# Adding 1e-5 to variances column by column, an attention layer's extra key kept inside its weight tile, and SBUF operands shifted to multiples of 128 bytes

**Profile.** How to read it: one execution, slowest core, us unless ns; L and a number is a source line. 1 busy time by engine, 2 the same in 40 slices (tenths; PEclk the granted TensorE clock), 3 DMA queues, 4 the chain that set the end, 5 groups by cost and what they waited for, 6 DMA issues and landing times.

```text
span 1060.7 us, 20845 instructions
## 1 busy us (share of the span) xinstructions
PE 1032.2 (97%) x8080; PEld 917.0 (86%) x8080; DVE 714.9 (67%) x1086; ACT 596.2 (56%) x1311; POOL 601.7 (57%) x627
## 2 busy tenths in 40 slices
PE   8999999999999999999999999999998999989988
PEld 7787888878888999999988999999998888778877
DVE  6987888899366565565567655665654378988751
ACT  6988788878633333223344223333226499999963
POOL 6874557465654344343287333553525689999860
PEclk9999999999999999999999999999999999999999
DMA  9200001000112222211130101110100000000000
GB/s 339 98 2 1 2 1 41 2 1 2 51 60 80 80 81 66 74 40 62 41 102 12 50 21 40 41 40 22 30 1 1 1 1 1 2 1 2 11 11 21
DMA packets 33786, 40.71 MB, mean 38 GB/s; under 512 B 2111, under 2 KB 31257, under 8 KB 32025
## 3 DMA queue, kind: packets, MB, share of 16 engines
q1 hardware_dynamic: 33689, 39.38, 11.4%
HBM read 38.32 MB, written 1.05 MB: 37 GB/s over the span
## 4 chain that ended last, share of the span: by engine, by line
PE 74%; POOL 8%; DVE 8%; ACT 5%; issue 5%; POOLq 0%; DVEq 0%; ACTq 0%
PE psum L789 14%; PE psum L683 9%; PE psum L671 8%; PE psum L803 7%; PE psum L849 7%; PE psum L709 5%; PE psum L837 5%; PE psum L817 4%; PE psum L602 4%; PE psum L699 3%; PE psum L724 2%; POOL C tile L1565 2%; PE psum L826 2%; PE psum L656 2%; ACT C tile L1364 2%
## 5 line engine op out<-in xcount | busy, mean ns | idle before, releaser
L1658 POOL TENSOR_TENSOR B tile<-B tile,B rec 128x1024 f32<-128x1024 f32 x32 | 60.8, 1899 | 204.2 <-DVE B rec L1150 204.2
L1571 POOL TENSOR_TENSOR A tile<-A tile,outer rec 128x1024 f32<-128x1024 f32 x48 | 90.7, 1897 | 74.7 <-DVE outer rec L1039 74.7
L1426 ACT ACTIVATE B own<-B max 128x8 f32<-128x8 f32 x32 | 6.7, 209 | 163.9 <-DVE B tile L1137 163.9
L1364 ACT ACTIVATE A tile<-A tile,outer min 128x128 f32<-128x128 f32 (+1 forms) x256 | 92.3, 452 | 6.1 <-DVE outer min L1032 6.0
L1282 ACT ACTIVATE B kT<-psum,B bcol 128x1024 f32<-128x1024 f32 x32 | 35.7, 1117 | 91.6 <-PE psum L789 91.6
L1364 ACT ACTIVATE C tile<-C tile,outer min 128x128 f32<-128x128 f32 x256 | 78.0, 402 | 2.1 <-DVE outer min L1032 2.1
L1178 DVE TENSOR_TENSOR x_all<-x_all,psum 128x512 f32<-128x512 f32 x64 | 42.6, 685 | 54.3 <-PE psum L849 54.3
L803 PE MATMUL psum<-B v hi,B cT hi 128*128 128x256 f32 x256 | 74.1, 289 | 0.3 <-ACT B kT L1282 0.3
L803 PE MATMUL psum<-B v hi,B cT lo 128*128 128x256 f32 x256 | 72.4, 283 | 0.0
L803 PE MATMUL psum<-B v lo,B cT hi 128*128 128x256 f32 x256 | 72.4, 283 | 0.0
L930 DVE TENSOR_SCALAR B qT<-psum,B bcol 128x1024 f32<-128x1024 f32 x32 | 41.1, 1283 | 43.3 <-PE psum L789 43.3
(11 more groups left out here) (240 smaller groups left out, 3362.4 us busy)
## 6 DMA issues: line engine op xcount, KB each, us to landing
weights<-in_weights_c SPq DMA_DIRECT2D x6, 1024.0 KB, 6.6
raw<-in_wq SPq DMA_DIRECT2D x32, 128.0 KB, 2.6
raw<-in_wk SPq DMA_DIRECT2D x32, 128.0 KB, 3.0
raw<-in_wv SPq DMA_DIRECT2D x16, 256.0 KB, 2.8
raw<-in_wo SPq DMA_DIRECT2D x16, 256.0 KB, 2.8
weights<-in_weights_a SPq DMA_DIRECT2D x1, 3072.0 KB, 21.7
weights<-in_weights_a SPq DMA_DIRECT2D x1, 2048.0 KB, 11.2
wide<-in_bias_v SPq DMA_DIRECT2D x2, 1024.0 KB, 11.5
```

The costliest lines, as they stand in the source:

```text
L1364: i = act.activation(of_head, of_head, ACT.Exp, bias=part.min[:, u % 4, h:h + 1], scale=-1.0)
L1571: pool.tensor_tensor(tile(u, ly.nk), tile(u, ly.nk), part.rec[:, u % 4, 0:ly.per].unsqueeze(2).to_broadcast([P, ly.per, ly.nk]), ALU.mult) ...
L1658: pool.tensor_tensor(tv, tv, m.brec[:, h, :].unsqueeze(2).to_broadcast([P, B, S]), ALU.mult).then_inc(s["normalised"].sem, s["normalised"] ...
```

**Starting point.**

- time, median of 3: 1059.0 us
- the profiled execution's own time: 1061.92 us
- its span: 1060.7 us
- TensorE busy (matmul): 1032.2 us, 97%
- VectorE busy: 714.9 us, 67%
- ScalarE busy: 596.2 us, 56%
- GpSimd busy: 601.7 us, 57%
- mean granted TensorE clock: 0.997
- chain that ended last: PE, POOL, DVE, ACT, issue: 74%, 8%, 8%, 5%, 5%

**Computes.**

```python
def _layer_norm(x, scale, offset):
    mu, var = jnp.mean(x, axis=-1, keepdims=True), jnp.var(x, axis=-1, keepdims=True)
    return (x - mu) * jax.lax.rsqrt(var + 1e-5) * scale + offset      # layer 1: RMS norm with 1e-6

def _cross_attention(q_in, kv_in, ...):                    # H = 16, K = 128
    qh, kh, vh = ...                                       # (b, 128, H, K) each
    kh = jnp.concatenate([kh, broadcast(bias_k)], axis=1)  # the layer's own key: key 128
    vh = jnp.concatenate([vh, broadcast(bias_v)], axis=1)
    logits = jnp.einsum('bqhk,bthk->bhqt', qh, kh) / scale
    weights = jax.nn.softmax(logits, axis=-1)              # over 129 keys
    ctx = jnp.einsum('bhqt,bthk->bqhk', weights, vh).reshape(b, q_len, H * K)
    return ctx @ wo + bo
```

**Change tried.** It does three things.

- Epsilon: where one VectorE instruction added epsilon to the variances of a stream's two batches, now one instruction for each batch does (the RMS norm of layer 1 takes two for each).
- The own key: each batch's part of the weight tile is 129 columns wide instead of 128. ScalarE writes relu(maximum) into column 128 as soon as the maximum is there, the exponentials then cover 1032 columns, the sum covers 129 keys, and the instruction that added the own key's share is gone, with its semaphore. The division and the transposes leave column 128 out.
- Places in SBUF: unused tiles of 24 and 8 columns and a pad of 8 columns in each weight tile of stage B shift what is allocated behind them; the small tile of the own key is gone.

```diff
+        sb("space", [P, 24])
...
-        self.bmax, self.own, self.sum, self.brec = (sb("B " + n, [P, 2, B]) for n in ("max", "own", "sum", "rec"))
+        self.bmax, self.sum, self.brec = (sb("B " + n, [P, 2, B]) for n in ("max", "sum", "rec"))
...
+        sb("more space", [P, 8])
...
-            self.btiles = [s2(f"tile{k}", [P, B * S]) for k in range(2)]
+            self.btiles = [s2(f"tile{k}", [P, B * (S + 1) + 8])[:, 0:B * (S + 1)] for k in range(2)]
...
-                i = pe.transpose(bank(4 + n)[:, k * P:(k + 1) * P], m.btiles[h][:, (4 * n + k) * P:(4 * n + k + 1) * P], m.ident[:, :])
+                i = pe.transpose(bank(4 + n)[:, k * P:(k + 1) * P], m.btiles[h][:, (4 * n + k) * (S + 1):(4 * n + k) * (S + 1) + S], m.ident[:, :])
...
             if rms:
-                dve.tensor_tensor(ve, mean, mean, ALU.mult).then_inc(s["stats_made"].sem, s["stats_made"].mark((event, "sq")))
-                dve.wait_ge(s["stats_made"].sem, s["stats_made"].at((event, "sq")))
-                i = dve.scalar_tensor_tensor(out=ve, in0=ve, scalar=1e-6, in1=var, op0=ALU.add, op1=ALU.add)
-            else:
-                i = dve.tensor_scalar(ve, var, 1e-5, None, ALU.add)
+                for b in range(SB):
+                    dve.tensor_scalar(ve[:, b:b + 1], mean[:, b:b + 1], mean[:, b:b + 1], var[:, b:b + 1], ALU.mult, ALU.add).then_inc(
+                        s["stats_made"].sem, s["stats_made"].mark((event, b, "sq")))
+                dve.wait_ge(s["stats_made"].sem, s["stats_made"].at((event, SB - 1, "sq")))
+                var = ve
+            for b in range(SB):
+                i = dve.tensor_scalar(ve[:, b:b + 1], var[:, b:b + 1], 1e-6 if rms else 1e-5, None, ALU.add)
...
-        dve.scalar_tensor_tensor(out=total, in0=m.own[:, h, :], scalar=1.0, in1=total, op0=ALU.min, op1=ALU.add).then_inc(s["total_made"].sem, s["total_made"].mark(event))
-        dve.wait_ge(s["total_made"].sem, s["total_made"].at(event))
...
+        act.wait_ge(s["max_made"].sem, s["max_made"].at((j, turn, h)))
+        if last:
+            act.wait_ge(s["summed"].sem, s["summed"].at((*last, h)))
+
+        own = m.btiles[h][:, :].rearrange("p (b k) -> p b k", k=S + 1)[:, :, S]
+        act.activation(own, m.bmax[:, h, :], ACT.Relu).then_inc(s["own_made"].sem, s["own_made"].mark((j, turn, h)))
+        act.wait_ge(s["own_made"].sem, s["own_made"].at((j, turn, h)))
         act.wait_ge(s["bshifted"].sem, s["bshifted"].at((j, turn, h)))
-        if last:
-            act.wait_ge(s["total_made"].sem, s["total_made"].at((*last, h)))
-        act.activation(m.own[:, h, :], m.bmax[:, h, :], ACT.Exp, scale=-1.0).then_inc(s["own_made"].sem, s["own_made"].mark((j, turn, h)))
         act.activation(m.btiles[h][:, :], m.btiles[h][:, :], ACT.Exp, scale=-1.0).then_inc(s["exp_made"].sem, s["exp_made"].mark((j, turn, h)))
```

More of the change, by code:

```diff
@@ L123 @@
     "pool_done", "hi_made", "lo_made", "lo_made_pool", "whi_made", "wlo_made", "bias_copied", "bias_v_copied", "bv_made",
-    "bq_drained", "bk_drained", "bv_drained", "bshifted", "own_made", "summed", "total_made", "normalised", "ot_hi", "ot_lo", "o_projected",
+    "bq_drained", "bk_drained", "bv_drained", "bshifted", "own_made", "summed", "normalised", "ot_hi", "ot_lo", "o_projected",
     "o_added", "x_biased",
@@ L1114, in next_stats @@
         dve.wait_ge(s["stats_made"].sem, s["stats_made"].at(("N", k, SB - 1, "mv")))
-        dve.tensor_scalar(m.nve[k][:, :], m.nmv[k][:, :, 1], 1e-5, None, ALU.add).then_inc(s["ve_made"].sem, s["ve_made"].mark(("N", k)))
+        for b in range(SB):
+            i = dve.tensor_scalar(m.nve[k][:, b:b + 1], m.nmv[k][:, b, 1:2], 1e-5, None, ALU.add)
+        i.then_inc(s["ve_made"].sem, s["ve_made"].mark(("N", k)))
     def queries_of(j, head):
@@ L1127, in exponentials @@
         sc = m.psum[:, 2 * h:2 * h + 2, :].rearrange("p a (b k) -> p (a b) k", k=S)
-        tv = m.btiles[h][:, :].rearrange("p (b k) -> p b k", k=S)
+        tv = m.btiles[h][:, :].rearrange("p (b k) -> p b k", k=S + 1)[:, :, 0:S]
         dve.wait_ge(s["scored"].sem, s["scored"].at(event))
@@ L1141, in divide_by_sum @@
         event, total, last = (j, turn, h), m.sum[:, h, :], earlier((j, turn), TURNS)
-        tv = m.btiles[h][:, :].rearrange("p (b k) -> p b k", k=S)
+        tv = m.btiles[h][:, :].rearrange("p (b k) -> p b k", k=S + 1)
         dve.wait_ge(s["exp_made"].sem, s["exp_made"].at(event))
```

**After the run.** About level: a run takes 0.3% less time than it did.

The changed kernel takes 1056.68 us (median of 11, 1055.88 to 1058.80), beside 1060.27 us for the kernel before (median of 11, the three of the table and eight more). The ratio is 0.997, with a 95% interval from 0.9961 to 0.9979: 0.3% or 3.2 us faster. The profiled execution took 1055.88 us, with a span of 1054.7 us and a granted clock of 1.0.

The account below looks back on a forecast made before the run. TensorE was taken to bound the kernel where the change acts. Own key -1.0, epsilon -0.3, places 0 and transposes +0.1 sum to -1.2 us, from 1059.0 to 1057.8 us, range 1055.3 to 1060.3 us.

Parts of the forecast that it names:

- Epsilon: Layer norms: two one-column steps instead of one two-column step, between 0.5 us lost and 1 us gained, taken as 0.3 gained.
- The own key: Stage B: a head's weights ready about 0.35 us earlier, shortening three TensorE waits, 1.0 us gained.
- Places in SBUF: Moved tiles: nothing in the matmuls points to a price of the old places, so 0.
- within 0.2%: Whole kernel's time within 0.2% of before, chance 0.56; faster by more had 0.33, slower by more 0.11.
- 11 us of latency: Stage B: weights about 0.35 us earlier over 32 heads; TensorE has other heads' work in between.
- the three waits that the list of waits names: Stage B: TensorE waits for the weights only three times, 2.0 us in all, each shorter by about 0.35 us.
- The transposes from rows 516 bytes apart: Stage B: transposes now read rows that begin 516 bytes apart, 0.1 us lost.
- The way to a slower kernel: Uneven rows or new places cost 256 stage B transposes some 15 ns each, or relu changes ScalarE's tables per head: 1063 us.

**Why the prediction was right about the side and wrong about the size.**

The measured change is 3.2 us (ratio 0.997, 0.9961 to 0.9979), forecast were 1.2 us. The time, 1056.68 us, lies in the stated range of 1055.3 to 1060.3 us, but "within 0.2%" was given the larger chance and it was faster by 0.3%. That the time lies in the range is in part luck: two terms of the sum, epsilon and the places, had the mechanism wrong, and both brought a gain.

The main cause, stated outright: TensorE bounds the kernel and gained time in three places. In the traces these are about 0.7 us in stage A and a few tenths in stage C from the MLPs' first-layer matmuls, which start closer together; 1.2 to 1.6 us in stage B from weights that are ready earlier; and some tenths from the layer norms in stage C. The timed runs show that the gain is kept only with the epsilon step split. With epsilon put back to two columns at once and all else changed, the kernel took 1.0012 of the time before (1060.91 us against 1059.86 us), and at a full clock as long as before (1058.95 and 1059.50 us). That the price is a step which GpSimd holds up is shown by one trace, where it accounts for some 1.6 us; the rest of the loss has no cause shown. With the stage tiles moved by another 64 bytes and all else changed, 1.9 of the 3.2 us were gone (ratio 0.9988); 0.8 us of that, in stage A, is a pitch slower than before's, so it overstates what the closer matmuls bring. None of the three parts alone gave a gain that can be measured over all its runs (ratios 1.0007 for the places, 0.9994 for the own key, 1.0004 for epsilon). At a full clock the own key alone was 0.7 us faster, 1058.56 us beside 1059.22 us.

- That TensorE bounds the kernel in stage B and that 11 us of latency would turn into very little: right. It was busy for 241.41 of 243.00 us after, as before.
- The own key, forecast 1.0 us: right in mechanism, mis-sized. With it alone the 256 transposes of stage B passed in 477.5 us in place of 478.7 us, and with the whole change in 477.1 us: 1.2 to 1.6 us. I counted only the three waits that the list of waits names. They shrank by 0.3 us together, and most of the rest came from pauses between the transposes of a few heads: steps of 346 and 428 ns between two starts became 109 ns, and pairs of steps like 164 and 175 ns became 110 and 111 ns.
- Epsilon, forecast 0.3 us by its own chain: the step that failed. The prediction says that the two-column step took 169 ns at best and 1678 at worst, and that it is held up at times. Its price was taken only where TensorE waited for normalised streams. A larger price lies elsewhere: while it is held, VectorE's next instruction, a minimum of the attention, can't start. In the kernel before the step in question took 0.84 us and ended as GpSimd's next instruction began. With epsilon put back in the changed kernel the same step took 2.75 us, until that next instruction had ended, although it started 0.8 us after the step; TensorE waited 2.25 us. What decides between the two is not shown: with the own key's column alone TensorE ran 0.9 us ahead of before and the step took 0.86 us, and in a kernel with 120 unused columns TensorE ran 3.7 us behind and it took 2.78 us. So it was luck that the kernel before paid so little here. One-column steps took 143 to 155 ns in all 56 cases. By the Trainium skill ("SBUF — State Buffer", section "Who interferes with whom") a VectorE instruction in a two-port mode and a GpSimd instruction block one another for the whole instruction; the trace agrees, the step ended at 923.4 us with GpSimd's. By the Trainium skill ("Advanced Engine Details and Errata", section "2x-2p Requirements") that mode wants the most major of the dimensions above one element to be even in source and destination, or odd and equal in both; a one-column step has no dimension above one. The trace agrees as far as it goes: none of the 56 was held, though no run here shows the mode itself.
- Places in SBUF, forecast 0, with "nothing in the matmuls points to a price of the old ones": wrong. The MLPs' first-layer matmuls had a pitch (the mean step between their starts) of 118.0 to 118.4 ns before and 113.3 to 117.8 ns after in stage A. Their single durations stayed at 280 ns; the price was in the steps between starts. That the places are multiples of 128 bytes is not the reason: with weights and stage tiles both at such multiples the pitch was 119.0 to 119.9 ns, the slowest of all. That the distance between the two operands counts is shown by a kernel in which neither lies at a multiple of 64 bytes but the distance is the changed kernel's: 113.3 to 114.3 ns in four of nine blocks.
- The transposes from rows 516 bytes apart, forecast 0.1 us lost: nothing was lost. One took 273 ns in the median before and after, with a pitch of 109 ns in both.
- The way to a slower kernel, uneven rows or a change of ScalarE's tables in every head: did not come. The relu took 198 to 218 ns, as the exponential had (208 to 211), and ScalarE loaded its tables 26 times in both traces, 1.28 us each. The price of this case does not add up either: 256 x 15 ns are 3.8 us, which from the forecast 1057.8 us gives 1061.6 us; 1063 us is 3.8 us above before, with no gain left in it.

What stays open: why the kernel after falls into the 113 to 114 ns pitch in five blocks of stage A and into 117.8 ns in the other four, what in TensorE's reads makes the distance count, and what decides whether a two-column step waits for one instruction of GpSimd or for two. The shares rest on one trace of each kernel; the ratios above are what the timed runs show.

**What to carry to other kernels.**

Small VectorE steps between GpSimd's long ones are to be judged by their longest duration and by what stands behind them on VectorE, not by who reads their result: one step of 169 ns took 2.75 us, and with such steps in place a gain of 3 us was gone. Parts that each measure as nothing can still be needed together; take a part away from the whole as well as trying it alone. Where the effect is under 0.3%, compare executions at the same granted clock too: the share of executions below a full clock went from 1 of 11 to 9 of 11 among these kernels. In a kernel bound by matmuls compare the steps between their starts, by the tiles they read, before calling the places of the tiles free.

**What the runs showed of the hardware.**

The pitch of the MLPs' first-layer matmuls (float32r, stationary operand among the weights, 256 moving columns in the tiles of the stage) goes with the distance in SBUF between the two operands, here given modulo 512 bytes; modulo 256 would keep the five values apart as well, and the runs don't tell which it is. The distances are worked out from the order and sizes of the tiles in each kernel, the pitches from starts in the traces, over the nine longest blocks of stage A:

| distance modulo 512 | kernels | pitch in stage A, ns |
|---|---|---|
| 256 | both unused tiles (24 and 8 columns) alone; whole change with the stage tiles moved by another 64 bytes | 119.0 to 119.9 |
| 224 | before; epsilon alone; first unused tile alone | 118.0 to 118.7 |
| 160 | own key alone | 117.2 to 118.9 |
| 320 | 24 unused columns ahead of the stage tiles, with and without 24 ahead of the weights | 117.7 to 117.9 |
| 192 | after; whole change without the epsilon step; 120 unused columns ahead of the stage tiles alone | 113.3 to 114.3 in some blocks, 117.6 to 117.8 in the others |

In stage C the close pitch isn't confined to 192: one block of 36 such matmuls had 114.9 ns in both kernels at 320, and 115.4 ns after. So the distance goes with the pitch and does not fix it by itself. Stage B's values and output matmuls, whose two operands lie in the stage tiles, kept their pitches of 119 to 120 ns in all of these kernels.

VectorE instructions that read two tiles in SBUF were held while GpSimd worked as well: two of 128x512, of 0.68 us each when undisturbed, took 2.44 us together in before and 5.07 us in the kernel with 120 unused columns.
